# A transformer decoder layer in fp32: the TensorE transposes of three stages read through fp32r views

### What is the reference?

```python
def attn(x, Wq, Wk, Wv, Wo):                 # 16 heads of 64, 4 key/value heads
    q, k = rope(x @ Wq), rope(x @ Wk);  v = x @ Wv
    att = einsum('bthgd,bshd->bhgts', q, k) / sqrt(64)
    att = softmax(where(causal, att, -inf))
    return einsum('bhgts,bshd->bthgd', att, v).reshape(b, t, d) @ Wo
def xattn(x, ctx, Wq, bq, Wk, bk):           # context 1024 x 512, D 128
    query = einsum('bnc,dc->bnd', ctx, Wq) + bq
    key   = einsum('bnc,dc->bnd', ctx, Wk) + bk
    attention = softmax(einsum('bnd,bmd->bnm', query, key))
    return einsum('bln,bmn->blm', x, attention)
x = layernorm(x + attn(x, ...))
x = layernorm(x + xattn(x, ctx, ...))
x = layernorm(x + (quant_e4m3(x) @ quant_e4m3(weight).T * scales).astype(bfloat16))
```

### What was edited?

Each tile that a transpose reads gets a second name of type fp32r at the same address, made by placing a tensor of that shape, taking its view and releasing it before the fp32 tensor is placed. The fp32 transposes of projection (line 304), attention (line 777) and cross attention (lines 1525, 1535, 1576 and 1586) read through these views, take ident_r instead of ident, and write PSUM through a view of type fp32r. Who writes and reads the tiles and banks otherwise stays as it was. The feed-forward stage is not touched.

```diff
@@ class Staging
+        self.cross_w_words, self.context_words = overlay(
+            ("xw_words", [P, 2, C], F32R), ("c_words", [P, self.CONTEXT_TILES, C], F32R))
@@ project_qkv
+        with nc.sbuf_tensor("x_words", [P, X_RING, D], F32R) as x_words:
+            x_words = x_words[:]
         x_in = sb("x_in", [P, X_RING, D])
...
-                        last = nc.tensor.transpose(ps_x[h][:, i * P:(i + 1) * P], x_in[:, t % X_RING, k * P:(k + 1) * P], K.ident[:])
+                        last = nc.tensor.transpose(ps_x[h][:, i * P:(i + 1) * P].bitcast(F32R), x_words[:, t % X_RING, k * P:(k + 1) * P],
+                                                   K.ident_r[:])
@@ attention
-        prob = [sb(f"prob{c}", [P, 2, CHUNK, (c + 1) * BANK]) for c in range(NC)]
+        prob, prob_words = [], []
+        for c in range(NC):
+            shape = [P, 2, CHUNK, (c + 1) * BANK]
+            with nc.sbuf_tensor(f"prob_words{c}", shape, F32R) as words:
+                prob_words.append(words[:])
+            prob.append(sb(f"prob{c}", shape))
...
-                    last = nc.tensor.transpose(ps_t[at % T_RING][:, i * P:(i + 1) * P],
-                                               prob[c][:, n // SLOT % 2, i, j * P:(j + 1) * P], K.ident[:])
+                    last = nc.tensor.transpose(ps_t[at % T_RING][:, i * P:(i + 1) * P].bitcast(F32R),
+                                               prob_words[c][:, n // SLOT % 2, i, j * P:(j + 1) * P], K.ident_r[:])
@@ cross_attention (the weights, the context and x are changed in the same way)
+        with nc.sbuf_tensor("att_words", [P, NT, T], F32R) as att_words:
+            att_words = att_words[:]
         att = sb("att", [P, NT, T])
...
-                        last = nc.tensor.transpose(ps_a[n % len(ps_a)][:, i * P:(i + 1) * P], att[:, m, k * P:(k + 1) * P], K.ident[:])
+                        last = nc.tensor.transpose(ps_a[n % len(ps_a)][:, i * P:(i + 1) * P].bitcast(F32R),
+                                                   att_words[:, m, k * P:(k + 1) * P], K.ident_r[:])
```

More of the change, by code:

```diff
@@ L1359, in cross_attention @@
         attT_lo = sb("attT_lo", [P, NT, T], F32R)
+        with nc.sbuf_tensor("x1_words", [P, X_RING, D], F32R) as x_words:
+            x_words = x_words[:]
         x_in = sb("x1_in", [P, X_RING, D])
@@ L1524, in _ @@
                 for k in range(KC):
-                    last = nc.tensor.transpose(first_c[i][:, k * P:(k + 1) * P], w_in[:, i, k * P:(k + 1) * P], K.ident[:])
+                    last = nc.tensor.transpose(first_c[i][:, k * P:(k + 1) * P].bitcast(F32R),
+                                               staging.cross_w_words[:, i, k * P:(k + 1) * P], K.ident_r[:])
                 last.then_inc(c_transposed, 1)
@@ L1534, in transpose_c @@
                 for k in range(KC):
-                    last = nc.tensor.transpose(c_bank(b, t)[:, k * P:(k + 1) * P], c_in[:, t % C_RING, k * P:(k + 1) * P],
-                                               K.ident[:])
+                    last = nc.tensor.transpose(c_bank(b, t)[:, k * P:(k + 1) * P].bitcast(F32R),
+                                               staging.context_words[:, t % C_RING, k * P:(k + 1) * P], K.ident_r[:])
                 last.then_inc(c_transposed, 1)
@@ L1585, in transpose_x @@
                     k = h * PER + i
-                    last = nc.tensor.transpose(ps_x[h][:, i * P:(i + 1) * P], x_in[:, r, k * P:(k + 1) * P], K.ident[:])
+                    last = nc.tensor.transpose(ps_x[h][:, i * P:(i + 1) * P].bitcast(F32R), x_words[:, r, k * P:(k + 1) * P],
+                                               K.ident_r[:])
                 last.then_inc(x_transposed, 1)
```

### Where does the old version spend its time?

How to read it: one execution, slowest core, us unless ns; L and a number is a source line. 1 busy time by engine, 2 the same in 40 slices (tenths; PEclk the granted TensorE clock), 3 DMA queues, 4 the chain that set the end, 5 groups by cost and what they waited for, 6 DMA issues and landing times. The chain is left out here.

```text
span 2695.5 us, 46754 instructions
## 1 busy us (share of the span) xinstructions
PE 2545.9 (94%) x14153; PEld 2070.4 (77%) x14153; DVE 1795.3 (67%) x3409; ACT 1317.1 (49%) x3163; POOL 993.6 (37%) x1362
## 2 busy tenths in 40 slices
PE   8999999979999999999999989999989999999797
PEld 6888888868877788878787867888867878787543
DVE  4333333359998889999898977644455556565698
ACT  3111111139888888889888972100132222231298
POOL 1222222226665566656566652111110101010297
PEclk9999999989999999999999999999999999999899
DMA  5333334332322222333222325543321222212265
GB/s 183 127 121 118 116 121 164 117 125 69 90 82 81 81 79 81 97 99 89 80 83 82 89 60 189 178 160 128 124 86 63 75 83 75 82 62 79 102 222 207
DMA packets 126746, 293.04 MB, mean 109 GB/s; under 512 B 10288, under 2 KB 34096, under 8 KB 126512
## 3 DMA queue, kind: packets, MB, share of 16 engines
q1 hardware_dynamic: 126512, 290.23, 32.2%
HBM read 155.98 MB, written 117.44 MB: 101 GB/s over the span
## 5 line engine op out<-in xcount | busy, mean ns | idle before, releaser
L956 POOL TENSOR_SCALAR prob<-prob,factor 128x512 f32<-128x512 f32 (+3 forms) x768 | 435.8, 587 | 393.5 <-DVE factor L902 393.5
L736 PE MATMUL ps_s<-kT,qT 128*128 128x512 f32 (+2 forms) x1536 | 475.1, 391 | 34.4 <-ACT prob L830 23.3
L830 ACT ACTIVATE prob<-ps_s,neg_max 128x512 f32<-128x512 f32 (+3 forms) x768 | 462.8, 603 | 57.8 <-DVE neg_max L878 57.4
L878 DVE TENSOR_REDUCE neg_max<-ps_s 128x1 f32<-128x512 f32 (+3 forms) x768 | 423.0, 551 | 101.2 <-PE ps_s L741 65.7
L777 PE MATMUL ps_t<-ident,prob 128*128 128x128 f32 x2304 | 384.9, 276 | 9.0 <-DVE pT_lo L913 7.5
L913 DVE TENSOR_TENSOR pT_lo<-ps_t,pT_hi 128x512 fp32r<-128x512 f32 (+2 forms) x640 | 383.5, 600 | 6.3 <-ACT pT_hi L843 5.7
L843 ACT ACTIVATE pT_hi<-ps_t 128x512 fp32r<-128x512 f32 (+2 forms) x640 | 352.9, 552 | 50.6 <-PE ps_t L777 48.5
L777 PEld LDWEIGHTS ps_t<-ident,prob 128*128 128x128 f32 x2304 | 278.0, 141 | 41.4 <-DVE pT_lo L913 9.0
L792 PE MATMUL ps_o<-pT_hi,v_sb 128*128 128x512 f32 (+2 forms) x640 | 262.1, 409 | 9.6 <-ACT y_both L849 9.6
L736 PEld LDWEIGHTS ps_s<-kT,qT 128*128 128x128 f32 x1536 | 238.4, 196 | 40.6 <-ACT prob L830 26.9
L364 ACT ACTIVATE split<-rot 128x1536 fp32r<-128x1536 f32 x32 | 47.7, 1490 | 447.1 <-POOL rot L457 447.1
(11 more groups left out here) (186 smaller groups left out, 4889.7 us busy)
## 6 DMA issues: line engine op xcount, KB each, us to landing
qkv<-split SPq DMA_DIRECT2D x32, 1536.0 KB, 6.3
qk_sb<-qkv SPq DMA_DIRECT2D x15, 2560.0 KB, 11.1
x_in<-x SPq DMA_DIRECT2D x64, 512.0 KB, 3.4
x_in<-in_x SPq DMA_DIRECT2D x32, 512.0 KB, 6.9
y_low<-y_both SPq DMA_DIRECT2D x128, 128.0 KB, 2.7
yT<-y_sb SPq DMA_DIRECT2D x128, 128.0 KB, 2.3
x_res<-in_x SPq DMA_DIRECT2D x32, 512.0 KB, 3.6
x<-x_res SPq DMA_DIRECT2D x32, 512.0 KB, 2.6
```

What stands on the lines that cost most here:

```text
L736: last = nc.tensor.matmul(out[:, 0:wide], qT[:, parity, tt * P:(tt + 1) * P], kT[:, group, part, first:first + wide], start=(part == 0), s ...
L830: nc.scalar.activation(prob[c][:, parity, i, first:first + width], ps_s[n % S_RING][:, 0:width], ACT.Exp, bias=neg_max[:, parity, p:p + 1] ...
L878: nc.vector.tensor_reduce(neg_max[:, parity, p:p + 1], ps_s[n % S_RING][:, 0:width], axis=AX.X, op=ALU.max, negate=True).then_inc(max_read ...
L956: nc.gpsimd.tensor_scalar(row, row, factor[:, parity, p:p + 1], 1.0, ALU.mult, ALU.mult).then_inc(p_normed, 1)
```

### What were the times without the change?

| | |
|---|---|
| time, median of 3 runs | 2698.51 us (2696.64 to 2699.53) |
| profiled execution | 2697.3 us, span 2695.5 us |
| TensorE matmul busy (PE) | 2545.9 us, 94% of the span |
| TensorE weight load busy (PEld) | 2070.4 us, 77% |
| VectorE busy (DVE) | 1795.3 us, 67% |
| ScalarE busy (ACT) | 1317.1 us, 49% |
| GpSimd busy (POOL) | 993.6 us, 37% |
| granted TensorE clock, mean | 0.977 |

### What happened to the run time?

About level: a run takes 0.33% less time than it did.

The changed kernel takes 2689.8 us (2686.37 to 2693.51, 8 runs) against 2698.57 us before (2695.76 to 2704.11, 8 runs): a ratio of 0.9967, 95% interval 0.9956 to 0.9977. It is 8.8 us shorter, a small difference, but one clear of the noise; some 82 us had been forecast (2616 us). The profiled execution took 2692.01 us, with a span of 2690.2 us against 2695.5 before; its mean granted clock is 0.957, against 0.977.

The account below looks back on a forecast made before the run. TensorE was taken to bound the kernel where the change acts. Savings of 11 (projection), 20 (cross attention) and 55 us (attention) sum to 86, less a few for stage fill: about 2616 us, 8 times in 10 between 2570 and 2652.

Parts of the forecast that it names:

- 135 us that the prediction took from busy times: TensorE time off the transposes: 11 us in projection, 20 us in cross attention, 104 us in attention.
- 45 ns off each transpose: All 3,200 transposes: fp32r takes 45 ns less each, a little under the 48 ns between 167 and 119 ns.
- the prediction's 11 us for the projection: Projection: 256 transposes stand in a busy TensorE queue, so 11 us go.
- 104 us of TensorE in attention: Attention: 2304 transposes at 45 ns each save 104 us of TensorE over some 1,010 us, about 41 in each 400.
- The limit passes to VectorE, and attention shortens by 55 us: Mid-attention: TensorE drops to 339 of 400 us, below VectorE's 361; 400 become about 378, 55 us off the stage.
- The clock as the way to lose: Attention and cross attention: a TensorE with more gaps is granted less clock, ending slower; chance of slower 0.02.
- The slower case of the prediction: Attention and cross attention: clock falls from 0.98 to about 0.88, time about 2720 us; chance of slower 0.02.
- Cross attention, 20 us: Cross attention: 17 us from x_in and context transposes between the products, plus 3 us from those of att.
- the transposes of the attention matrix would give little: Cross attention: 256 transposes of att count as 3 us, since ScalarE and VectorE splits would set the pace.

### Why was the prediction wrong?

**The cause.** The fp32r transposes relieved TensorE's queue of about 40 us and not of the 135 us that the prediction took from busy times, and most of the 40 us was given back in attention. There, every four heads, TensorE waits for VectorE, and its clock falls to half (1.2 instead of 2.4 GHz) in that wait or just behind it. Both were there before the change, and both grew with it. The time went from 2698.57 to 2689.8 us. Attention, relieved of about 29 us, became 1.2 us shorter: TensorE's idle time there rose from 74.5 to 88.3 us, and its busy time fell by 15.0 us only, as 124 us of the stage ran at half clock instead of 66. With twelve products of a zero block put into the wait, once per group of four heads, the changed kernel took 2665.4 us and the old one 2692.8 us, so that the change was then worth 27.4 us.

**45 ns off each transpose: wrong, and the largest step.** The prediction divided a group's busy time by its count, 167 ns for an fp32 transpose and 119 ns for an fp32r one. A group's busy time includes the tail of each burst, which overlaps the next group's matmuls: four fp32 transposes last 0.60 us, but the products behind them start after 0.35 us. From the start of a group of four to the start of what follows, the traces show 356 ns for fp32 and 296 ns for fp32r: 15 ns each. With this the prediction's 11 us for the projection become 5 us (2.9 were measured), and its 104 us of TensorE in attention become 29 us.

**The limit passes to VectorE, and attention shortens by 55 us: wrong.** Attention took 1045.7 us before and 1044.5 us after. The prediction set average busy shares of 400 us against each other. Read by pairs of heads, the stage has two parts. In a steady pair (28.67 us before, 28.07 after) ScalarE, and not VectorE with its 25.9 us, was busy for 27.5 us already, so there was little left to gain: 0.6 us, or 9.3 us over the 15 steady pairs. Around a change of head group VectorE, not short of work time but held for 3.9 to 5.5 us on a 4- or 8-column operation, keeps TensorE waiting. There the earlier arrival of TensorE lengthened the wait, from 38 to 46 us over 14 changes, and the 14 pairs of heads around them became 8.5 us longer.

The Trainium skill, "SBUF — State Buffer", section "Who interferes with whom", says that a VectorE instruction with two SBUF inputs contends with a GpSimd instruction that reads SBUF, and that the one that comes second is blocked entirely. The trace agrees: with two small SBUF operands one VectorE operation took 3.96 us, where another of the same shape took 0.15 us, and it ended with the last of GpSimd's copies. It was held through several GpSimd instructions in a row here, an addition of 1.29 us and copies of 2.37 us.

**The clock as the way to lose, with the clock at 0.98 judged to hold: the mechanism was named and its chance misjudged.** The prediction had the clock fall in gaps of a less busy TensorE, and held it unlikely because the stretches showed 0.98 to 1.00. The average hid the places: but for one fall at the start of attention and one at its end, in both kernels, each fall in the stage stood in a wait at a change of head group or at most 1.6 us behind it. Before the change it fell after all seven of the waits of 3.05 to 3.08 us and after one of the seven of 2.11 to 2.52 us; afterwards the waits were 2.84 to 4.08 us and it fell after all 14. In the pairs of heads between the changes it never fell, in either kernel. Half-clock time in attention went from 66 to 124 us. What this cost can be estimated: the transposes saved TensorE about 29 us of work there, and its busy time fell by 15.0 us, so about 14 us went to slower work, and 13.8 us to more idle time.

That the place matters is shown and not only argued. Over the 14 pairs of heads around a change, twelve zero products in each wait, 42.2 us of added work, cut TensorE's idle time by 34.4 us and the time by 23.1 us, with 23.9 us of half clock instead of 95.6, and VectorE was held as long as before. The whole kernel became 24.4 us shorter by the medians. The same products placed where TensorE does not wait made it 39 us longer. The slower case of the prediction, a clock of 0.88 and 2720 us, did not come: the granted clock went from 0.97 to 0.94 in attention and from 0.98 to 0.94 in cross attention, and what the transposes saved outweighed it.

The Trainium skill, "TensorE: Matmul & The Clock Gate", section "HAM oscillation — how this bites in real kernels", tells of matmul bursts between which the engine waits, so that each burst starts cold. The trace agrees in that the clock falls with the wait, but here the work just behind it could still run at full clock: after a wait of 3.03 us two score products took 0.70 us, and two of the same shape 1.8 us later took 1.18 us.

**Cross attention, 20 us: wrong, by the price of a transpose and by the clock.** The stage became 1.2 us shorter. Its four batches of products went from some 462 to some 458 us in sum, where the transposes between them save about 6 us, and the lead-in to the first batch grew from 41.9 to 44.8 us with 10 us more of half clock. That the transposes of the attention matrix would give little was right: in the last three batches their phase took 9.3 to 9.4 us before and 9.4 to 9.5 us after.

**What stays open.** With the zero products in the waits, 51 us of half clock remained in attention and 65 us in cross attention, so the full worth of the transposes at an undisturbed clock was not measured. In the nine pairs of heads around a change that kept the full clock in both kernels with these products, the changed one was 1.2 us a pair shorter (290.1 against 300.5 us in sum), which is at least what its transposes save there; in a steady pair the two differed by 0.6 us in the median. Whether the shorter transposes also make the clock more likely to fall in attention, beside the longer waits, was not separated: after waits under 2.6 us it sometimes fell and sometimes held. Zero products in cross attention were not tried.

### What carries over to other kernels?

Price a shorter instruction by the time from its start to the start of the next one on its engine, in the stretch where it stands; a group's busy time and the mean of one include a tail that overlaps what follows. Before counting a saving on TensorE, look at the waits of that stretch one by one and at the clock behind each: an engine that comes earlier to a fixed wait waits longer, and may leave it at half clock. Here the next gain lies in the wait itself: with seven eighths of GpSimd's key doubling left out from the second head group on, work that the kernel needs, the unchanged kernel was 41.6 us shorter.

### What did the runs show of the hardware that was not expected?

The same transposes, over the same time, kept the clock up in one type and not in the other. In the phase that turns the attention matrix, where ScalarE's splits set the pace (9.3 us busy of 9.4), two batches of the kernel before by stretch (its length in us, then the busy us of TensorE's matmuls and weight loads, VectorE, ScalarE and GpSimd, then the granted clock):

```profile
2153.00:2162.30 9.30, 9.24 (x65) 6.63 (x63) 8.14 (x15) 9.29 (x17) 2.10 (x2) 1.00 0.00 1
2285.10:2294.50 9.40, 9.30 (x65) 6.67 (x63) 8.11 (x15) 9.35 (x17) 2.17 (x2) 1.00 0.00 0
```

The same two batches of the changed kernel:

```profile
2150.10:2159.50 9.40, 8.49 (x65) 6.94 (x63) 8.21 (x15) 9.18 (x17) 2.10 (x2) 0.84 0.00 1
2282.60:2292.10 9.50, 8.86 (x65) 7.73 (x63) 8.25 (x15) 9.28 (x17) 2.12 (x2) 0.69 0.00 0
```

The clock went from 1.00 to 0.84 and 0.69, with TensorE busy for 8.5 to 8.9 us instead of 9.2 to 9.3, and the phase is as long as it was to 0.1 us. The products behind it then begin at half clock. Adding work to TensorE can also shorten a kernel: 16 times twelve products of 3.0 us made the changed kernel 24.4 us faster.
